# An inverse Haar transform regrouped so that VectorE reads one PSUM and one SBUF tile

## What was changed

The four bands now come in the order 2, 3, 0, 1. Gelu of band 0 is written back into its own PSUM bank, the other three go to SBUF. VectorE forms the sum and the difference of bands 0 and 1 in PSUM, scales each by 0.5 and adds x, which gives a part of each of the four pixels; for pixel (0, 0) that part stays in PSUM. GpSimd forms the sum and the difference of bands 2 and 3, ScalarE halves them in place, and they are added to the parts: by VectorE for pixel (0, 0), by GpSimd for the other three. The statistics of a piece are taken one piece later. TensorE may refill the four banks of a piece once VectorE's last instruction on it is done, where it waited for each Gelu before.

```diff
@@ -571,9 +571,8 @@
         z_hi = sb("z_hi", [P, SPLITS, CHUNK], F32R)
         z_lo = sb("z_lo", [P, SPLITS, CHUNK], F32R)
         xc = sb("xc", [P, 2, XROW])
-        g = sb("g", [P, 2, BANDS, CHUNK])
-        fly = sb("fly", [P, 2, BANDS, CHUNK])
-        corner = sb("corner", [P, 2, CHUNK])
+        g = sb("g", [P, 2, BANDS - 1, CHUNK])
+        half = sb("half", [P, 2, 2, CHUNK])
         x1 = sb("x1", [P, 2, XLINES, 2, SRUN, W2])
 
         eps_set = sem("head_eps_set")
@@ -590,10 +589,12 @@
         bn_ready = sem("bn2_ready")
         bands_ready = sem("bands_ready")
         g_ready = sem("g_ready")
-        fly_ready = sem("fly_ready")
-        corner_ready = sem("corner_ready")
-        half_sum = sem("half_sum")
-        x1_ready = sem("x1_ready")
+        upper_ready = sem("upper_ready")
+        lower_ready = sem("lower_ready")
+        half_ready = sem("half_ready")
+        part_ready = sem("part_ready")
+        own_ready = sem("own_ready")
+        pool_ready = sem("pool_ready")
         xc_in = [sem(f"xc_in{n}") for n in range(2)]
         x1_out = [sem(f"x1_out{n}") for n in range(2)]
         gn_step = sem("gn2_step")
@@ -603,6 +604,18 @@
         gn_sel = sem("gn2_sel")
         gn_std = sem("gn2_std")
 
+
+        ORDER = [2, 3, 0, 1]
+        PIXELS = [(0, 0), (0, 1), (1, 0), (1, 1)]
+        OWN = PIXELS[0]
+
+        def grid(t):
+            return t.rearrange("p (i j) -> p i j", j=W2)
+
+        def piece_of(u):
+            now = x1[:, u // SRUN % 2, :, :, u % SRUN, :]
+            return now, now.rearrange("p (i a) b j -> p a b i j", a=2)
+
         block = ctx.enter_context(nc.Block())
 
         @block.sync
@@ -615,10 +628,12 @@
             load(1, 1)
             for u in range(PIECES):
                 k, p = u // PAIRS, u % PAIRS
-                sp.wait_ge(x1_ready, u + 1)
+                sp.wait_ge(part_ready, (u + 1) * TAPS)
                 if u + 2 < PIECES:
                     load(u + 2, u % 2)
                 if u % SRUN == SRUN - 1:
+                    sp.wait_ge(own_ready, u + 1)
+                    sp.wait_ge(pool_ready, u + 1)
                     m = u // SRUN
                     for bh in range(2):
                         for dx in range(2):
@@ -649,14 +664,14 @@
             pe.wait_ge(bn_ready, 1)
             for u in range(PIECES):
                 k, p = u // PAIRS, u % PAIRS
-                for n in range(BANDS):
-                    if u >= 2:
-                        pe.wait_ge(g_ready, (u - 2) * BANDS + n + 1)
+                if u >= 2:
+                    pe.wait_ge(own_ready, u - 1)
+                for n in ORDER:
                     nc.tensor.matmul(bank[u % 2 * 4 + n][:, :], c2[:, n, :], z[:, p, k * CHUNK:(k + 1) * CHUNK],
                                      start=True, stop=True).then_inc(bands_ready, 1)
 
             pe.wait_ge(gn_mv, 1)
-            pe.wait_ge(g_ready, PIECES * BANDS)
+            pe.wait_ge(own_ready, PIECES)
             nc.tensor.matmul(bank[0][:, 0:PAIRS], matrix(M_GN), affine[:, 0, :], start=True, stop=True)\
                 .then_inc(gn_mean, 1)
             pe.wait_ge(gn_var, 1)
@@ -684,12 +699,17 @@
             act.wait_ge(bn_ready, 1)
             for u in range(PIECES):
                 q = u % 2
-                if u >= 2:
-                    act.wait_ge(fly_ready, u - 1)
-                for n in range(BANDS):
-                    act.wait_ge(bands_ready, u * BANDS + n + 1)
-                    nc.scalar.activation(g[:, q, n, :], bank[q * 4 + n][:, :], ACT.Gelu,
+                for i, n in enumerate(ORDER):
+                    act.wait_ge(bands_ready, u * BANDS + i + 1)
+                    if u >= 2 and i == 0:
+                        act.wait_ge(lower_ready, u - 1)
+                    if u >= 2 and n == 1:
+                        act.wait_ge(upper_ready, 2 * (u - 1))
+                    dst = bank[q * 4][:, :] if n == 0 else g[:, q, n - 1, :]
+                    nc.scalar.activation(dst, bank[q * 4 + n][:, :], ACT.Gelu,
                                          bias=affine[:, 3, n:n + 1], scale=affine[:, 2, n:n + 1]).then_inc(g_ready, 1)
+                act.wait_ge(lower_ready, u + 1)
+                nc.scalar.activation(half[:, q, :, :], half[:, q, :, :], ACT.Copy, scale=0.5).then_inc(half_ready, 1)
             act.wait_ge(gn_sel, 1)
             for s in range(HALVES):
                 last = nc.scalar.activation(gn2_scale[:, s, :], bank[3 + s][:, 0:PAIRS], ACT.Sqrt, bias=epst[:, 0:1])
@@ -708,20 +728,29 @@
                 if u >= SPLITS:
                     pool.wait_ge(band_done, (u - SPLITS + 1) * BANDS)
                 low(z_lo[:, q, :], z[:, p, k * CHUNK:(k + 1) * CHUNK], z_hi[:, q, :], u + 2)
+            def lower(u):
+                q = u % 2
+                pool.wait_ge(g_ready, u * BANDS + 2)
+                if u >= 2:
+                    pool.wait_ge(own_ready, u - 1)
+                    pool.wait_ge(pool_ready, u - 1)
+                nc.gpsimd.tensor_tensor(half[:, q, 0, :], g[:, q, 1, :], g[:, q, 2, :], ALU.add)
+                nc.gpsimd.tensor_tensor(half[:, q, 1, :], g[:, q, 1, :], g[:, q, 2, :], ALU.subtract)\
+                    .then_inc(lower_ready, 1)
+
+            lower(0)
             for u in range(PIECES):
-                q = u % 2
-                pool.wait_ge(g_ready, (u + 1) * BANDS)
-                if u >= 2:
-                    pool.wait_ge(x1_ready, u - 1)
-                nc.gpsimd.tensor_tensor(fly[:, q, 0, :], g[:, q, 0, :], g[:, q, 1, :], ALU.add)
-                nc.gpsimd.tensor_tensor(fly[:, q, 1, :], g[:, q, 0, :], g[:, q, 1, :], ALU.subtract)
-                nc.gpsimd.tensor_tensor(fly[:, q, 2, :], g[:, q, 2, :], g[:, q, 3, :], ALU.add)
-                nc.gpsimd.tensor_tensor(fly[:, q, 3, :], g[:, q, 2, :], g[:, q, 3, :], ALU.subtract)\
-                    .then_inc(fly_ready, 1)
-
-                pool.wait_ge(fly_ready, u + 1)
-                nc.gpsimd.tensor_tensor(corner[:, q, :], fly[:, q, 0, :], fly[:, q, 2, :], ALU.add)\
-                    .then_inc(corner_ready, 1)
+                if u + 1 < PIECES:
+                    lower(u + 1)
+                pool.wait_ge(half_ready, u + 1)
+                now, ov = piece_of(u)
+                for i, (dy, dx) in enumerate(PIXELS):
+                    if (dy, dx) == OWN:
+                        continue
+                    pool.wait_ge(part_ready, u * TAPS + i + 1)
+                    last = nc.gpsimd.tensor_tensor(ov[:, dy, dx], ov[:, dy, dx], grid(half[:, u % 2, dy, :]),
+                                                   ALU.subtract if dx else ALU.add)
+                last.then_inc(pool_ready, 1)
 
         @block.vector
         def _(dve):
@@ -754,37 +783,44 @@
             link(nc.vector.tensor_tensor(dev[:, 1, :], dev[:, 0, :], affine[:, 2, :], ALU.mult))
             nc.vector.tensor_tensor(affine[:, 3, :], dev[:, 1, :], pcol(P_B2, BANDS), ALU.add).then_inc(bn_ready, 1)
 
+            def statistics(u):
+                k, p = u // PAIRS, u % PAIRS
+                now, ov = piece_of(u)
+                dve.wait_ge(own_ready, u + 1)
+                dve.wait_ge(pool_ready, u + 1)
+                for s in range(XST):
+                    last = nc.vector.bn_stats(xs_stats[:, p, k * XST + s, :],
+                                              now[:, s * SLINES:(s + 1) * SLINES].rearrange("p h b j -> p (h b) j"))
+                last.then_inc(gn_step, 1)
+
             for u in range(PIECES):
-                q, k, p, m = u % 2, u // PAIRS, u % PAIRS, u // SRUN
-                dve.wait_ge(fly_ready, u + 1)
+                q, m = u % 2, u // SRUN
+                now, ov = piece_of(u)
+                xv = xc[:, q, :].rearrange("p (i a j b) -> p a b i j", a=2, j=W2, b=2)
+                upper = [bank[q * 4 + 1], bank[q * 4]]
+                dve.wait_ge(g_ready, (u + 1) * BANDS)
+                nc.vector.tensor_tensor(upper[0][:, :], bank[q * 4][:, :], g[:, q, 0, :], ALU.add)\
+                    .then_inc(upper_ready, 1)
+                nc.vector.tensor_tensor(upper[1][:, :], bank[q * 4][:, :], g[:, q, 0, :], ALU.subtract)\
+                    .then_inc(upper_ready, 1)
                 dve.wait_ge(xc_in[q], 16 * (u // 2 + 1))
                 if m >= 2 and u % SRUN == 0:
                     dve.wait_ge(x1_out[m % 2], 16 * 4 * (m // 2))
-                xv = xc[:, q, :].rearrange("p (i a j b) -> p a b i j", a=2, j=W2, b=2)
-                now = x1[:, m % 2, :, :, u % SRUN, :]
-                ov = now.rearrange("p (i a) b j -> p a b i j", a=2)
-
-                def grid(t):
-                    return t.rearrange("p (i j) -> p i j", j=W2)
-
-                PIXELS = [(0, 1), (1, 0), (1, 1)]
-                for dy, dx in PIXELS:
-                    nc.vector.scalar_tensor_tensor(out=ov[:, dy, dx], in0=grid(fly[:, q, dy, :]), scalar=0.5,
+                dve.wait_ge(upper_ready, 2 * u + 1)
+                for i, (dy, dx) in enumerate(PIXELS):
```

(26 more changed lines are left out.)

## What the kernel has to compute

```python
h = gelu(batchnorm(conv1x1(h, w_c2, b_c2), bn2_g, bn2_b))     # 64 -> 256 channels, 64 x 64
ll, lh, hl, hh = four groups of 64 channels of h
y00 = (ll + lh + hl + hh) * 0.5
y01 = (ll + lh - hl - hh) * 0.5
y10 = (ll - lh + hl - hh) * 0.5
y11 = (ll - lh - hl + hh) * 0.5
x1 = x + interleave(y00, y01, y10, y11)                       # 128 x 128 again
...
out = x1 + sweeps(groupnorm(x1))       # four directional recurrences, one line after another
```

## Where the time went without the edit

| | |
|---|---|
| time, median of 3 | 3250.06 us (3249.17 to 3252.33) |
| profiled execution, span | 3248.6 us |
| TensorE matmul busy | 2833.8 us, 87% |
| VectorE busy | 1934.5 us, 60% |
| ScalarE busy | 666.8 us, 21% |
| GpSimd busy | 509.1 us, 16% |
| second pass of the head | starts at about 510 us; the last statistics end at about 831 us |
| L691, Gelu of one band, 128 x 512 | x128, mean 776 ns |
| L655, matmul of one band | x256 (two records for each of 128 matmuls), mean 844 ns |
| DMA in the second pass | 210 GB/s |

### Profiler output for the unedited kernel

One profiled execution on the slowest core, in us unless ns is written; L12 is line 12 of the kernel. 1 busy time (PEld: TensorE's weight loads), 2 busy tenths in 40 slices (PEclk: granted clock), 3 DMA queues, 4 the chain that ended last, 5 costly groups with the idle time before them and its releaser, 6 DMA issues. The chain is left out here.

```text
span 3248.6 us, 59497 instructions
## 1 busy us (share of the span) xinstructions
PE 2833.8 (87%) x21626; PEld 2546.0 (78%) x21626; DVE 1934.5 (60%) x4965; ACT 666.8 (21%) x1502; POOL 509.1 (16%) x315
## 2 busy tenths in 40 slices
PE   5968696554599999999999996999999999999980
PEld 2423282221599999999999996999999999999980
DVE  6657798999544444456666664444444466666661
ACT  1164223222500055520000000310355500000000
POOL 0065146777000000000000224000000000000410
PEclk9988898776799999999999998999999999999995
DMA  6300004777960000000000153861000000000428
GB/s 272 154 16 0 26 1 115 209 207 207 273 96 6 0 0 0 0 0 0 0 0 0 17 87 97 254 137 29 0 0 0 0 0 0 0 0 0 77 34 198
DMA packets 445717, 204.17 MB, mean 63 GB/s; under 512 B 274928, under 2 KB 439024, under 8 KB 439408
## 3 DMA queue, kind: packets, MB, share of 16 engines
q1 hardware_dynamic: 445680, 203.75, 24.3%
HBM read 136.59 MB, written 67.11 MB: 63 GB/s over the span
## 5 line engine op out<-in xcount | busy, mean ns | idle before, releaser
L973 PE MATMUL bank<-line,taps 128*128 128x128 f32 x20320 | 2274.8, 274 | 43.6 <-DVE line L1008 41.9
L973 PEld LDWEIGHTS bank<-line,taps 128*128 128x128 f32 x20320 | 2273.8, 191 | 44.5 <-DVE line L1008 42.4
L996 DVE SCALAR_TENSOR_TENSOR line<-bank,y 128x128 f32<-128x128 f32 x2032 | 676.1, 333 | 1058.0 <-PE bank L973 1054.8
L998 DVE SCALAR_TENSOR_TENSOR y<-bank,y 128x128 f32 (+1 forms) x1520 | 566.4, 373 | 0.0
L857 POOL TENSOR_TENSOR y<-y,res 128x1024 f32<-128x1024 f32 x50 | 124.5, 2530 | 2226.8 <-DVE y L998 2122.1
L953 ACT ACTIVATE y<-fresh 64x128 f32 (+1 forms) x1024 | 325.4, 318 | 654.0 <-DVE fresh L998 648.0
L655 PE MATMUL bank<-z,c 128*128 128x512 f32 x256 | 173.8, 844 | 115.1 <-ACT g L691 112.2
L655 PEld LDWEIGHTS bank<-z,c 128*128 128x128 f32 x256 | 67.3, 274 | 220.8 <-ACT g L691 152.7
L942 ACT ACTIVATE y<-y,gn_bias,gn_scale x128 | 93.7, 802 | 677.7 <-DMA y<-x_rows 676.3
L998 DVE SCALAR_TENSOR_TENSOR fresh<-bank,y 128x128 f32<-128x128 f32 x512 | 143.8, 281 | 0.0
L772 DVE SCALAR_TENSOR_TENSOR x<-fly,xc 128x512 f32<-128x512 f32 x96 | 128.8, 1393 | 12.1 <-POOL fly L719 12.1
(11 more groups left out here) (129 smaller groups left out, 995.7 us busy)
## 6 DMA issues: line engine op xcount, KB each, us to landing
xb<-in_x SPq DMA_DIRECT2D x16, 2048.0 KB, 16.9
xc<-in_x SPq DMA_DIRECT2D x32, 1024.0 KB, 5.8
x_rows<-x SPq DMA_DIRECT2D x64, 512.0 KB, 7.9
y<-x_rows SPq DMA_DIRECT2D x32, 1024.0 KB, 8.1
res<-x_rows SPq DMA_DIRECT2D x512, 64.0 KB, 2.7
out<-y SPq DMA_DIRECT2D x128, 256.0 KB, 4.9
taps<-in_kern SPq DMA_DIRECT2D x1, 1280.0 KB, 5.5
mat<-in_mats SPq DMA_DIRECT2D x1, 384.0 KB, 7.7
```

The source lines that it names most:

```text
L973: last = nc.tensor.matmul(sums(c, sweep, parity), taps[:, sweep * SHIFTS + d, :], line[:, c, :, d:d + W2], start=(d == 0), stop=(d == SHIF ...
L996: nc.vector.scalar_tensor_tensor(out=inner(line, c), in0=sums(c, sweep, parity), scalar=0.0, in1=src, op0=ALU.max, op1=ALU.add).then_inc(l ...
L998: nc.vector.scalar_tensor_tensor(out=dst, in0=sums(c, sweep, parity), scalar=0.0, in1=src, op0=ALU.max, op1=ALU.add).then_inc(y_ready[c], 1)
```

## Expected

The prediction took VectorE to set the head's second pass before and the DMA to limit it next, at 8.0 us a piece: 32 x (9.9 - 8.0) = 61 us, less some 4, gains 57 us, so 3193 us, range 3170 to 3226.

## Measured

Faster: a run takes 2.2% less time than it did.

The changed kernel took 3176.87 us (median; 3175.88 to 3180.88), the kernel before 3249.61 us beside it: a ratio of 0.9777, 95% interval 0.9765 to 0.9789, or 72.7 us less. The profiled execution has a span of 3178.8 us, 69.8 us less than before.

What follows compares the result with a forecast made beforehand.

Steps and rivals of the forecast that it cites:

- Main cause: Second pass of the head: VectorE with two SBUF inputs and GpSimd hold each other up; three instructions take 4.11 instead of 1.88 us.
- VectorE's new work per piece: Second pass of the head: seven instructions of 0.63 us and 2.47 us of statistics, 6.9 us a piece.
- GpSimd's five instructions: Second pass of the head: five instructions at 1.27 us, 6.3 us of GpSimd a piece.
- ScalarE's halving: Second pass of the head: halving of twice the width, estimated at 1.3 us within ScalarE's 4.4 us a piece.
- The next limit: Second pass of the head: the DMA limits next, a share of 0.78 of 10 us, 7.8 us a piece.
- The other bound of the prediction: Second pass of the head: DMA needs 7.1 us a piece if the 1.10 share reached at 850 to 870 us is full.
- The step that was mis-sized: Second pass of the head: 32 pieces going from 9.9 to 8.0 us give 61 us, less some 4: 57 us gained.
- a pipeline one piece deeper at its end: End of the head's second pass: the deeper pipeline was expected to cost some 4 us.
- The 8.0 us for a piece: Second pass of the head: period taken for all 32 pieces, allowing for DMA bursts and engines waiting for one another.
- The way it could have ended slower: Second pass: PSUM operands don't free VectorE from GpSimd; 12.1 us a piece, kernel 3320 us; chance of slower 0.05.
- that price: The slower case's cost: seven VectorE instructions at 1.37 us plus statistics, 12.1 us a piece, 32 x 2.2 us more.

## Review

### Why the prediction was right on the cause and short on the size

The prediction was 3193 us, a gain of 57 us, in a range of 3170 to 3226; measured were 3176.87 us, a gain of 72.7 us.

**Main cause.** In the second pass of the head VectorE added two SBUF tiles while GpSimd read SBUF as well, and each delayed the other. Three runs show it. With the changed kernel's VectorE operands moved from PSUM back to SBUF, and nothing else, it took 3243.57 us, so 66.7 of the 72.7 us were gone. With the kernel before left as it was but GpSimd's instructions cut from 512 to 16 columns it took 3168.25 us, and VectorE's first three instructions of a piece fell from 1743 to 684 ns at the median. With both, the operands in SBUF and GpSimd at 16 columns, the changed kernel took 3160.67 us, so the place of the operands alone costs nothing. The prediction had said this from two facts of the profile: the same kind of instruction took 0.63 us without GpSimd and 1.37 us beside it, and VectorE instructions with one PSUM input never grew longer where GpSimd worked (in the sweeps, 0.42 to 0.43 us each between 1848 and 1886 us, while GpSimd was busy throughout). The Trainium skill's page "SBUF — State Buffer", section "Who interferes with whom", states it too: a VectorE instruction with two SBUF inputs contends with a GpSimd instruction that reads SBUF, and one with at most one SBUF input, outside the two-port performance modes, does not. The traces agree, with at most 0.71 us for each of VectorE's arithmetic instructions after the change.

**VectorE's new work per piece.** It was put at 6.9 us. Right: with the loads of x left out VectorE was busy for 154.4 us of 160, a piece took 6.74 us and the kernel 3144.96 us.

**GpSimd and ScalarE.** GpSimd's five instructions were put at 1.27 us each, and came out at 1.27 us. ScalarE's halving was put at 1.3 us and took 1.06 us. Neither sets the mean length of a piece; GpSimd runs back to back through every second one (6.4 us) and then waits.

**The next limit.** The prediction named the DMA, and from a share of 0.78 in a piece of nearly 10 us worked out 7.8 us. After the first five pieces the share stands at 1.00 and a piece takes 8.0 us (7.8 us if the sixth, which ends in a long wait for x, is left out). Loads of x left out took another 32 us off the kernel, which shows that the DMA's work on x and x1 sets the pass now. It isn't a fixed floor: with four buffers for x instead of two the same bytes took 7.28 us a piece in the mean instead of 7.70, at the same share. The other bound of the prediction, 7.1 us if a share of 1.10 counts as full, didn't hold: that share was seen with loads alone, and in this mix of loads and stores the share stood at 1.00 with 265 GB/s.

**The step that was mis-sized.** The sum was 1.9 us for each of 32 pieces, less 4 us for a pipeline one piece deeper at its end. The 8.0 us for a piece were right in the steady part, though there pieces alternate between 6.4 and some 8 to 11 us: 26 pieces at 8.0 us in the mean instead of 10.0 gave 51.8 us. What the sum left out is the start. There x for two pieces is already loaded and nothing has to be stored yet, and the first five pieces came 6.1 us apart instead of 9.2: 15.4 us, where 1.9 us each would be 9.5. And at the end nothing was lost: GpSimd's first instruction of the last piece started 18.4 us ahead of the last statistics before and 17.5 us after. Together the pass from GpSimd's first start to the last statistics shrank from 324.2 us (506.5 to 830.7) to 256.1 us (505.5 to 761.6), 68.1 us instead of 57. That the mean piece, 7.70 us, equals share times period before, 0.78 x 9.88, is in part luck: it averages a start that the DMA doesn't hold up and a steady part at 7.8 to 8.0 us.

**Later statistics.** The work overlapped well because the statistics come a piece later: with them taken at once a piece took 8.68 us and the kernel 3210.72 us, as VectorE then waits for GpSimd's sums of the same piece. That 34 us hang on this detail the prediction didn't say.

**The way it could have ended slower.** The fear was that PSUM operands don't free VectorE, at 3320 us. Even with all operands back in SBUF the kernel took 3243.57 us: that price had charged 1.37 us to each of VectorE's seven instructions, and their mean there was 1.0 us.

**Open.** Two more buffers for x gave 12.5 us (3164.32 us), more than the earlier start of two loads explains. Between 540 and 700 us the DMA moved 278 instead of 268 GB/s at an equal share, and no run tells why. All these transfers go through one queue, SyncE's; no run splits them.

### What to carry to other kernels

Where one line of VectorE has two lengths in the trace, look at what GpSimd does in the long ones; if both read SBUF and VectorE has two SBUF inputs, let one of them come from PSUM (where the matmul's result already was) before shortening the work. Before forecasting the gain, multiply the DMA share by the period of the steady part: that product, 0.78 x 10.0 = 7.8 us here, came within 3% of the new period there (7.8 to 8.0 us), though other buffering moved the same bytes faster. Look at the start of a pass by itself: with buffers still free it isn't held by the DMA. Work that waits for another engine belongs one piece later, or the freed time goes into that wait.

### What the runs showed of the hardware beyond the expectation

- The delay isn't one for one instruction. With VectorE's operands in SBUF and GpSimd's instructions only 16 columns wide (0.22 us at best), the profile records some of them at 1.94 us and one at 3.73 us. Each of these lasts through VectorE's back-to-back instructions with two SBUF inputs, the longest through six of them, and ends when VectorE turns to the statistics, which have one input. The Trainium skill's page "SBUF — State Buffer", section "SBUF: two separate sides", says that whichever starts first "gets the pair for the whole instruction" while the other waits; here the measurement decides: GpSimd waited for more than one instruction of VectorE. With the same SBUF operands and GpSimd at full width the two alternated in some stretches (about 1.7 us for an instruction of either), and in others single instructions of GpSimd lasted up to 5.39 us. What decides between the two is not shown.
- GpSimd and VectorE need not lose alike, and a median can hide the loss. In the kernel before, the means of VectorE's seven arithmetic instructions of a piece add up to 8.0 us, 3.2 us above seven times 0.69, and those of GpSimd's five to 7.5 us, 1.2 us above five times 1.27. With the new grouping and SBUF operands each engine lost 2.3 to 2.4 us a piece, though VectorE's three adds of x into the output kept a median of 0.68 us (mean 1.19 us).
- A DMA share of 1.00 is no fixed rate: 268 GB/s after the change, 278 with four buffers for x, between 540 and 700 us with loads and stores in both. And share doesn't follow bytes: without the loads of x, half of the bytes, it was still 0.83, at 153 GB/s.
